# P turned and multiplied in float32, row sums from the exp, transposing DMAs for the state, in a four-layer graph network

## The edit

P is turned as before, but taken out of PSUM once, in float32 (ring `T.pt` of four). V stays one float32 array, and P times V becomes float32 products that write O by feature: four heads stand on the four 32-partition groups of a bank. Row sums come from `accum_out` of the exp; their reciprocals are spread over a bank by 16 products with the identity for each four heads and thread, and one wide multiplication normalises. This removes the transposes of O and GpSimd's part of the split. The weights of q and k are permuted on the host so that one DMA stacks four heads (48 DMAs in place of 96). In the steps the state is turned by transposing DMAs; the low parts `hn_lo` and `hf_lo` move from GpSimd to VectorE. Idle products ahead of the norm and the stacks go. Slots of attention are cut into three strands (scores, turns, values) with a new merge order; the load order and the layout of x and of the output in DRAM change too.

```diff
-WARM_UP, WARM_NORM, WARM_STACK = 44, 24, 16
+GROUP = UNITS // QUADS
+TURNS = UNITS + QUADS
+RING = 4
+ACT_TURNS = (2, 5, 8, 11, 14, 17)
+WARM_UP = 44
...
-                        nc.tensor.matmul(o_, ph, T.v_hi[:, vr, h, 0:HD + 1], start=m == 0, stop=False)
-                        nc.tensor.matmul(o_[:, 0:HD], ph, T.v_lo[:, vr, h, :], start=False, stop=False)
-                        last = nc.tensor.matmul(o_, pl, T.v_hi[:, vr, h, 0:HD + 1], start=False, stop=m == KT - 1)
...
+        def pe_turn(pe, T, k):
...
+            if place is None:
+                pe.wait_ge(T.S["rec"], QUADS * L + half + 1)
+                for r in range(RT):
+                    for i in range(QUAD):
+                        last = nc.tensor.matmul(bank[i * HD:(i + 1) * HD, r * P:(r + 1) * P],
+                                                T.rec[:, half, r, i:i + 1].to_broadcast([P, HD]), ident[:, :], start=True, stop=True)
...
+        def pe_values(pe, T, k):
...
+            for m in range(KT):
+                for pair in range(2):
+                    u = UNITS * L + GROUP * half + 2 * r + pair
+                    for j, h in enumerate(heads_of(half, pair)):
+                        c, i = (2 * pair + j) * HD, j * KT + m
+                        last = nc.tensor.matmul(T.OB[c:c + HD, r * P:(r + 1) * P], T.v_32[:, b * KT + m, h * HD:(h + 1) * HD],
+                                                T.pt[:, u % RING, i * P:(i + 1) * P], start=m == 0, stop=m == KT - 1)
+            last.then_inc(T.S["pv"], 1)
...
+        def act_scores(act, T, u):
...
+                nc.scalar.activation(T.p_sb[:, u % 3, j, :], T.sp[:, u % 3, j, :], ACT.Exp, bias=T.s_min[:, u % 3, j:j + 1], scale=-1.0,
+                                     accum_out=T.sums[:, half, r, i:i + 1]).then_inc(T.S["p_exp"], 1)
...
+        def act_turn(act, T, k):
...
+            nc.scalar.activation(T.pt[:, u % RING, :], T.PT[v % 2][:, :], ACT.Copy).then_inc(T.S["pt_act"], 1)
...
+        def dve_turn(dve, T, k):
...
+            V.tensor_copy(T.pt[:, u % RING, :], T.PT[v % 2][:, :]).then_inc(T.S["pt_dve"], 1)
...
+        def dve_values(dve, T, k):
...
+                V.tensor_tensor(T.on[:, :], T.OB[:, :], T.rb[:, :], ALU.mult).then_inc(T.S["on"], 1)
...
-                G.tensor_tensor(hi, copy, zero[:, 0:1].to_broadcast([P, 2 * KT * P]), ALU.add).then_inc(T.S["pt_hi_pool"], 1)
-                    G.tensor_tensor(lo, copy, hi, ALU.subtract).then_inc(T.S["pt_lo_pool"], 1)
...
+        def sp_a(sp_, T, k, part):
+            s, c = step_of(k)
+            if s is not None and c in (14, 15) and s < STEPS - 1 and part < 2:
+
+                t = c - 14
+                name, src, dst = (("hf_hi", T.hf_hi, T.hn_hi), ("hf_lo", T.hf_lo, T.hn_lo))[part]
+                sp_.wait_ge(T.S[name], 2 + 2 * s + t + 1)
+                sp_.dma_start_transpose(dst[:, :, t * P:(t + 1) * P], src[:, t, :]).then_inc(T.S[("hn_hi_t", "hn_lo_t")[part]], 16)
...
-                    for i in (2 * half, 2 * half + 1):
-                        for m, src in enumerate(parts):
-                            sp_.dma_start(dst[m * HD:(m + 1) * HD, i:H:P // HD, :],
-                                          src[i * HD:(i + 1) * HD, :, :]).then_inc(T.S[("stack1", "stack2")[half]], 16)
+                sp_.dma_start(buf[row * HD:(row + 1) * HD, t * QUAD:(t + 1) * QUAD, :], src[:, t, :]).then_inc(T.S[("stack1", "stack2")[t]], 16)
```

More of the change, by code:

```diff
@@ L61, with turned, turn_of @@
 PARTS = 3
-POOL_UNITS = (3, 5, 7, 9, 11, 13)
-def split_by(n, pool):
-    return sum((u % UNITS in POOL_UNITS) == pool for u in range(n))
-WARM_UP, WARM_NORM, WARM_STACK = 44, 24, 16
 PROLOGUE = 2
-SLOTS = PROLOGUE + (A_SLOTS + B_SLOTS) * PARTS
+GROUP = UNITS // QUADS
[3 more added lines that the diff above has]
+WARM_UP = 44
+def turned(n, act):
+    return sum((v % TURNS in ACT_TURNS) == act for v in range(n))
+def turn_of(u):
+    layer, u = divmod(u, UNITS)
+    return TURNS * layer + u + u // GROUP
 class Thread:
@@ L235, in unit, with heads_of, turn @@
         def unit(u):
-            half, place = divmod(u, UNITS // 2)
-            return place // 2, 2 * half + 4 * (place % 2), half, place % 4
+            half, place = divmod(u, GROUP)
+            return place // 2, half, place % 2
+        def heads_of(half, pair):
+            return [QUAD * half + 2 * pair + j for j in range(2)]
+        def turn(v):
+            half, place = divmod(v % TURNS, GROUP + 1)
+            return half, (place if place < GROUP else None)
         def mm3(o, l, r, start, stop, more=False):
@@ L391, in pe_a @@
                 last.then_inc(T.S["fill_x"], 1)
-            if c == 14 and part < 2:
+            if c == 14 and s == STEPS - 1 and part < 2:
                 if part == 0:
@@ L403, in pe_b @@
             wq_, wk_, wv_, wo_ = (("q2", "k2", "v2", "o2"), ("q3", "k3", "v3", "o3"))[L]
[L404 to L410, removed]
+            if c in (3, 4, 7, OUT0 + 3) and part == 0:
+                weights(pe, {3: wq_, 4: wk_, 7: wv_, OUT0 + 3: wo_}[c])
             if c == 0 and part < KT:
@@ L418, in pe_b @@
                 to_features(T.LOW, (T.x2, T.x3)[L], part).then_inc(T.S["xf_fill"], 1)
-            if c in (3, 4) and part == 0:
+            if c in (3, 5) and part == 0:
                 if c == 3:
@@ L426, in pe_b @@
                         pe.wait_ge(T.S["xf_hi"], 2 * L + j + 1)
-                    by_feature_hi(T.HIGH, wq_, T.xf_hi, c - 3, j, j == 0)
-            if c in (3, 4) and part == 1:
+                    by_feature_hi(T.HIGH, wq_, T.xf_hi, (c - 3) // 2, j, j == 0)
+            if c in (3, 5) and part == 1:
                 for j in range(KT):
@@ L432, in pe_b @@
                         pe.wait_ge(T.S["xf_lo"], 2 * L + j + 1)
-                    last = by_feature_lo(T.HIGH, wq_, T.xf_lo, c - 3, j, j == KT - 1)
+                    last = by_feature_lo(T.HIGH, wq_, T.xf_lo, (c - 3) // 2, j, j == KT - 1)
                 last.then_inc(T.S["qk_fill"], 1)
-            if c in (5, 6) and part == 0:
-                by_feature(T.LOW, wk_, XF, c - 5, True, True).then_inc(T.S["qk_fill"], 1)
+            if c in (4, 6) and part == 0:
+                by_feature(T.LOW, wk_, XF, (c - 4) // 2, True, True).then_inc(T.S["qk_fill"], 1)
             if c in (7, 8) and part == 0:
@@ L442, in pe_b @@
                 by_node(T.HIGH, wv_, XF, c - 7).then_inc(T.S["v_fill"], 1)
[L443 to L471, removed]
-                    h = h0 + j
-                    o_ = T.OB[:, (2 * place + j) * (HD + 1):(2 * place + j + 1) * (HD + 1)]
-                    for m in range(KT):
-                        i = j * KT + m
-                        ph = T.pt_hi[:, w_ % 3, i * P:(i + 1) * P]
-                        pl = T.pt_lo[:, w_ % 3, i * P:(i + 1) * P]
-                        vr = b * KT + m
-                        nc.tensor.matmul(o_, ph, T.v_hi[:, vr, h, 0:HD + 1], start=m == 0, stop=False)
-                        nc.tensor.matmul(o_[:, 0:HD], ph, T.v_lo[:, vr, h, :], start=False, stop=False)
-                        last = nc.tensor.matmul(o_, pl, T.v_hi[:, vr, h, 0:HD + 1], start=False, stop=m == KT - 1)
-                last.then_inc(T.S["pv"], 1)
@@ L483, in pe_b @@
-            if 0 <= u < UNITS and part == 2:
-                pe.wait_ge(T.S["p_exp"], 2 * (u0 + u + 1))
-                if u == 0:
-                    pe.wait_ge(T.S["v_lo"], 2 * L + 2)
-                elif u > 1:
-                    if u - 2 in POOL_UNITS:
-                        pe.wait_ge(T.S["pt_out"], u0 + u - 1)
-                    else:
-                        pe.wait_ge(T.S["pt_lo_dve"], split_by(u0 + u - 1, False))
-                for j in range(2):
-                    for m in range(KT):
-                        i = j * KT + m
-                        last = nc.tensor.transpose(T.PT[u % 2][:, i * P:(i + 1) * P],
-                                                   T.p_sb[:, u % 3, j, m * P:(m + 1) * P], ident[:, :])
-                last.then_inc(T.S["pt_fill"], 1)
@@ L500, in pe_b @@
-            if c == OUT0 and part < KT:
-                if part == 0:
-                    pe.wait_ge(T.S["norm"], RT * (L + 1))
-                to_features(T.LOW, T.oN, part).then_inc(T.S["of_fill"], 1)
             if c in (OUT0 + 3, OUT0 + 4) and part == 0:
@@ L509, in pe_b, with pe_scores @@
                 by_node(T.HIGH, wo_, OF, c - OUT0 - 3).then_inc(T.S["o_fill"], 1)
+        def pe_scores(pe, T, u):
+            L, n = divmod(u, UNITS)
+            if n == 0:
+                pe.wait_ge(T.S["stack1"], (L + 1) * 6 * 16)
+            else:
+                pe.wait_ge(T.S["s_min"], 2 * u)
+            if n == GROUP:
+                pe.wait_ge(T.S["stack2"], (L + 1) * 6 * 16)
+            r, half, pair = unit(n)
+            b = r // KT
+            for j, h in enumerate(heads_of(half, pair)):
+                last = nc.tensor.matmul(T.SC[:, j * N:(j + 1) * N], T.qs[:, h, r * P:(r + 1) * P],
```

(223 more changed lines are left out.)

220 lines of the change are left out of this document (80 added, 140 removed).

## What the kernel has to compute

```python
def layernorm(x): return (x - mean(x)) / sqrt(var(x) + 1e-5)
x = layernorm(x + (adj @ x) @ W + b0)                       # L0
h = x                                                       # L1: three gated steps
for _ in range(3):
    av = concat([adj @ h, adj @ h])
    z = sigmoid(av @ w3.T + b3 + h @ u3.T + bu3)
    r = sigmoid(av @ w4.T + b4 + h @ u3.T + bu3)
    hv = tanh(av @ w5.T + b5 + (r * h) @ u5.T + bu5)
    h = (1 - z) * h + z * hv
x = layernorm(x + h)
# L2: 8 heads of 32; scores / sqrt(32) + (1 - adj) * -1e9; softmax; @ v; @ Wo + bo
x = layernorm(x + attention2(x))
# L3: the same with -inf where adj == 0, then o + layernorm(o) * gamma + beta
x = layernorm(x + attention3(x))
```

## Baseline

| | |
|---|---|
| median of 3 (lowest, highest) | 309.8 us (309.74, 327.26) |
| profiled execution, its own time | 310.05 us |
| its span, slowest core (all cores) | 308.3 us (304.3 to 308.3) |
| granted TensorE clock, mean of a core | 0.923 to 0.944 |
| TensorE busy | 258.8 us, 84% |
| VectorE busy | 234.7 us, 76% |
| ScalarE busy | 173.7 us, 56% |
| GpSimd busy | 148.0 us, 48% |

### Profiler output for the unedited kernel

How to read it: one execution, slowest core, us unless ns; L and a number is a source line. 1 busy time by engine, 2 the same in 40 slices (tenths; PEclk the granted TensorE clock), 3 DMA queues, 4 the chain that set the end, 5 groups by cost and what they waited for, 6 DMA issues and landing times. The chain is left out here.

```text
span 308.3 us, 6374 instructions; the slowest of 8 cores (304.3 to 308.3 us)
## 1 busy us (share of the span) xinstructions
PE 258.8 (84%) x2324; PEld 178.4 (58%) x2324; DVE 234.7 (76%) x619; ACT 173.7 (56%) x344; POOL 148.0 (48%) x146
## 2 busy tenths in 40 slices
PE   5895999929999999998699888969989988985720
PEld 5585664416645555543648677857666867874510
DVE  2489669986364655587969998996698898999786
ACT  3426692704354555245169999945348899974100
POOL 0099434563054833357230548765050545877252
PEclk9796999977999999999979999986999999999575
DMA  6992000000000000001333300000233330000102
GB/s 141 272 343 115 3 0 2 1 1 0 2 0 0 2 0 0 2 0 34 86 87 101 86 24 2 2 1 3 61 89 92 98 77 3 2 0 2 35 1 102
DMA packets 11327, 14.44 MB, mean 47 GB/s; under 512 B 1952, under 2 KB 10144, under 8 KB 11168
## 3 DMA queue, kind: packets, MB, share of 16 engines
q1 hardware_dynamic: 11296, 14.04, 16.9%
HBM read 6.69 MB, written 1.05 MB: 25 GB/s over the span
## 5 line engine op out<-in xcount | busy, mean ns | idle before, releaser
L626 ACT ACTIVATE p_sb<-sp,s_min 128x256 f32<-128x256 f32 x128 | 57.5, 506 | 8.3 <-DVE s_min L803 8.1
L803 DVE CUSTOM_DVE_ANT_0 sp<-bank,neg_mask 128x256 f32<-128x256 f32 x128 | 48.1, 419 | 5.2 <-issue 3.8
L925 POOL TENSOR_TENSOR pt_hi<-pt,zero 128x512 f16<-128x512 f32 x24 | 25.2, 1050 | 47.8 <-ACT pt L614 47.7
L497 PE MATMUL bank<-ident,p_sb 128*128 128x128 f32 x256 | 40.3, 283 | 2.6 <-DVE pt_lo L661 2.1
L497 PEld LDWEIGHTS bank<-ident,p_sb 128*128 128x128 f32 x256 | 28.2, 143 | 4.3 <-issue 1.8
L479 PE MATMUL bank<-v_hi,pt_hi 128*128 128x33 f16 x256 | 25.4, 179 | 5.9 <-POOL pt_lo L928 3.9
L897 POOL TENSOR_TENSOR keep<-tz,hF 128x512 f32<-128x512 f32 x12 | 16.4, 1363 | 26.9 <-ACT tz L560 26.9
L458 PE MATMUL bank<-ks,qs 96*128 96x256 f16 x128 | 24.3, 276 | 5.8 <-DVE s_min L803 4.4
L928 POOL TENSOR_TENSOR pt_lo<-pt,pt_hi 128x512 f16<-128x512 f32 x24 | 27.9, 1164 | 1.6
L661 DVE TENSOR_TENSOR pt_lo<-bank,pt_hi 128x512 f16<-128x512 f32 x40 | 27.1, 683 | 1.6 <-ACT pt_hi L618 1.6
L250 PE MATMUL bank<-af_hi,W_hi 128*128 128x512 f16 x72 | 27.3, 379 | 0.0
(11 more groups left out here) (137 smaller groups left out, 707.0 us busy)
## 6 DMA issues: line engine op xcount, KB each, us to landing
raw_b<-in_weights SPq DMA_DIRECT2D x1, 2304.0 KB, 18.4
qs<-q_hi SPq DMA_DIRECT2D x32, 64.0 KB, 2.0
ks<-k_hi SPq DMA_DIRECT2D x32, 64.0 KB, 2.0
raw_a<-in_weights SPq DMA_DIRECT2D x3, 512.0 KB, 11.9
rows<-in_x SPq DMA_DIRECT2D x4, 256.0 KB, 7.4
raw_a<-in_weights SPq DMA_DIRECT2D x4, 256.0 KB, 10.1
qs<-q_lo SPq DMA_DIRECT2D x16, 64.0 KB, 2.0
ks<-k_lo SPq DMA_DIRECT2D x16, 64.0 KB, 2.0
```

Source lines behind the costliest of these rows:

```text
L497: last = nc.tensor.transpose(T.PT[u % 2][:, i * P:(i + 1) * P], T.p_sb[:, u % 3, j, m * P:(m + 1) * P], ident[:, :])
L626: A(T.p_sb[:, n % 3, j, :], T.sp[:, n % 3, j, :], ACT.Exp, bias=T.s_min[:, n % 3, j:j + 1], scale=-1.0).then_inc(T.S["p_exp"], 1)
L803: V.tensor_tensor_reduce(out=T.sp[:, n % 3, j, :], in0=T.SC[:, j * N:(j + 1) * N], in1=neg_mask[:, L, unit(n)[0] % KT, :], scale=1.0 / (WS ...
L925: G.tensor_tensor(hi, copy, zero[:, 0:1].to_broadcast([P, 2 * KT * P]), ALU.add).then_inc(T.S["pt_hi_pool"], 1)
```

## A guess before measuring

TensorE was taken to bound the gated steps, VectorE and ScalarE attention. Seven to thirteen us from attention and 4 from the steps, plus shorter hand-overs, with TensorE about even, give about 294 us, range 277 to 319.

## Timing with the edit

Run time went down by 2.9%.

The changed kernel takes 300.8 us (median of 10 runs, 299.4 to 301.6) against 309.9 us before: the ratio is 0.9706 with a 95% interval of 0.9680 to 0.9732, 9 us faster.
The page of the changed kernel (span 299.5 us, core 1), busy time of each engine, and the groups that answer to the earlier trace rows: the turn of P, its copies out of PSUM, the exp with its accumulator's read, and P times V.

A forecast was written before the change was run, and what follows sets the result against it.

The forecast's parts named there:

- TensorE is busy 71.8 of 78 us: Gated graph steps, 60 to 138 us: TensorE was taken as the bound, busy 71.8 of 78 us.
- Seven to thirteen us from attention: Attention: about 7 us go from VectorE and about 13 us from ScalarE, the two engines taken to bound it.
- the terms that the forecast put at 35 us: VectorE in attention: 48 copies at 600 ns and eight wide products, 35 us in all, so about 7 us go.
- 13 were forecast: ScalarE in attention: 24 of 64 evacuations remain, accumulator reads add some 10 us, so about 13 us go.
- TensorE about even: TensorE, attention: 20 us more if products run one after another, some 25 less if side by side; partial overlap taken.
- The state's transposes leave TensorE (5 us) ... the other strand's work should hide them: Graph steps: 5 us of transposes leave TensorE, and 16 DMAs take over, hidden by the other strand's work.
- The forecast of 4 us from the steps: Graph steps: 4 us gained as the state's transposes leave TensorE; VectorE gets 12 subtractions but was idle 30 of 78 us.
- The strongest way to slower: float32 products run one by one: Attention: float32 products cost more than a turn, TensorE grows 30 us, time 325 us; slower by over 2% 0.23.

## Looking back

### Why the prediction held in total and missed where the time came from

The forecast was 294 us (277 to 319), faster with a chance of 0.60; the result is 300.8 us, 9 us faster where 16 were forecast. The direction and the range held. The account of it did not, and that the range held is in good part luck: most of the gain came from a cause that the forecast did not have.

**The main cause, absent from the prediction.** In the kernel before, five small VectorE operations that prepare the attention masks stood in VectorE's order between two halves of an operand that TensorE needed, some 80 us before the masks were used. TensorE idled 5.57 us at 61 to 67 us, and its granted clock fell: 0.68 on average in the stretch 62 to 70 us and 0.92 in 70 to 80, with 0.50 in 66 to 71, against 1.00 before and after. The change's new merge order puts them elsewhere. With these operations alone moved in the kernel before, the kernel took 0.9767 of its time (0.9724 to 0.9810), 7 of the 9 us, and the time from the first to the last state update fell from 89.8 to 82.4 us (81.1 in the changed kernel). The changed kernel under the old order in the steps began attention at 153.4 us, like the kernel before at 153.0, while the changed kernel begins at 145.8. The prediction took the new order for granted and priced only operations. A look at TensorE's longest single waits would have shown the 5.57 us; the forecast said "TensorE is busy 71.8 of 78 us", and most of the missing 6.2 us were this one wait.

**"Seven to thirteen us from attention."** This step failed. From the first masked minimum to the last it took 123.6 us after and 124.6 us before, and 123.6 us too in the kernel before with the masks alone moved. So no part even of this 1 us is shown to come from the new attention. VectorE's copies were put at 600 ns and took 684, and there are 48 of them for 40 subtractions of 683 ns: that part rose from 27.1 to 32.0 us. With the wide products (5.5 us) and the reciprocals (1.9 us), the terms that the forecast put at 35 us came to 39.4. Over the whole attention stretch VectorE was busy 107.6 of 124.0 us after and 108.6 of 125.0 us before. ScalarE became lighter by 7 us in those stretches (92.1 against 99.5), where 13 were forecast, but it was no bound: without the accumulator's reads it lost a further 10 us and the kernel took 300.8 us, as with them. With VectorE's copies cut by 11 us, the kernel lost 3 us. The forecast turned the lighter work of two engines into time of the kernel as though nothing else held attention back. It also put the stacking DMAs at nothing: TensorE waits 7.1 us for them in the attention of the changed kernel, where it waited 1.3 us before.

**"TensorE about even."** The mechanism fits, the price was wrong on the safe side. The forecast put 40 us for P times V in float32 and 20 us for spreading the reciprocals; the groups are busy 20.4 and 8.6 us. In the forecast's own sum this gives 11 us less in place of even, and TensorE's total fell from 258.8 to 247.9 us. Eight products of 128 columns (two instructions each, for four heads and two key halves) take 0.64 us from the first start to the last end, and serve two units; before, the twelve float16 products of one unit took 0.46 us (183.33 to 183.79 us). The Trainium skill, "TensorE: Matmul & The Clock Gate", section "Part 3: Packing small matmuls — row/col tiling", says that small products placed on different 32x32 tiles of the array run concurrently in it. The trace is in line with this: the instructions start 24 ns apart ((0.64 - 0.28) / 15), so a product of two takes 48 ns, and a turn of P, as many columns but 128 partitions of output, 120 ns ((0.64 - 0.28) / 3 in the kernel before). A turn is another kind of instruction, and no run put these products on one group of partitions, so their running side by side is not isolated. How much of this reached the end is open: with P times V halved the kernel took 0.9657 of the time of the kernel before, against 0.9706, and the intervals overlap, at a lower granted clock (0.918 to 0.923 against 0.938 to 0.944).

**"The state's transposes leave TensorE (5 us) ... the other strand's work should hide them."** The DMAs were hidden: no wait of TensorE for them is listed in the steps of the changed kernel. Under the old order of work, the steps took 88.8 us with the turn on TensorE and 86.9 us with the DMAs, so the turn gave about 2 us. The forecast of 4 us from the steps was too low, and for another reason than it gave: they are 8.7 us shorter, 7.4 of it by moving the masks alone.

**"The strongest way to slower: float32 products run one by one."** They did not cost more than a turn: one starts every 48 ns, a turn every 120 ns, and TensorE's total fell by 11 us.

What stays open: the 2 us between moving the masks alone (0.9767) and the whole change (0.9706) are not assigned to a part, and the two intervals touch. What bounds attention besides VectorE was not isolated; the 7.1 us for which TensorE waits for the stacking DMAs were seen, but no run removed them.

### What to carry to other kernels

Before pricing a rewrite, list the bottleneck engine's longest single waits and ask what its releaser was doing just before: here one preparation slot, placed too early in a neighbour's order, cost 7 us, and the new attention gave about 1 us at most. When a change comes with a new order of work, put the order on the old kernel first. And where several engines are each busy for 75 to 90% of a stretch, the saving on one of them is not the saving of the kernel: cutting 10 us from ScalarE gave nothing, 11 us from VectorE gave 3.

### What the runs showed of the hardware

- A stall can cost more than its length. After 5.57 us of idleness TensorE, at a granted clock of 1.00 before, was granted 0.68 on average over 62 to 70 us, and it was at 1.00 again by 80 us. In 66 to 71 us it was granted 0.50, the lower of its two levels (1.2 of 2.4 GHz), and products of 512 columns started 0.43 us apart in place of 0.22. Moving the masks alone gave 7 us, for 5.6 us of idleness.
- The same masks' operation took 1.49 us while GpSimd was multiplying and 0.42 us in the changed kernel at 131.4 us. The Trainium skill, "SBUF — State Buffer", section "SBUF: two separate sides", says that GpSimd and certain operations of VectorE share a port pair, which the one that starts first holds for its whole instruction while the other waits. The trace agrees: in the kernel before the GpSimd operation had started first, at 59.16 us against 59.67. In the changed kernel VectorE was first, at 130.24 us against 130.33, and ran four operations without a pause until 132.2 us; there it is the GpSimd operation that is long, 3.00 us, where its kind takes 1.6 us on average. So the port also made the stall longer: the five preparing operations took 5.6 us where they stood before and 3.4 us in the changed kernel.

The kernel before, core 1:

```profile
59.16 1.71 POOL L897 TENSOR_TENSOR keep<-tz,hF 128x512 f32<-128x512 f32 x1
...
59.67 1.49 DVE L1047 TENSOR_SCALAR neg_mask<-raw_b 128x512 f32<-128x512 f32 x1
```

The changed kernel, core 1:

```profile
130.24 0.68 DVE L685 TENSOR_TENSOR rh_lo<-tr,rh_hi 128x512 f16<-128x512 f32 x1
...
130.33 3.00 POOL L936 TENSOR_TENSOR keep<-hF,keep 128x512 f32<-128x512 f32 x1
...
131.44 0.42 DVE L1074 TENSOR_SCALAR neg_mask<-raw_b 128x512 f32<-128x512 f32 x1
```

- Taking 128x512 float32 values out of PSUM costs VectorE 684 ns as a copy and 683 ns as a subtraction of an SBUF operand: writing one array in float32 in place of two in float16 saved nothing on this engine.
- The accumulator's read behind an exp of 256 columns is listed at 191 ns, but it costs 90 ns in a row of exps (0.49 us from start to start in place of 0.40 in the kernel before).
